# Layer 0 of a graph network: the selections' weights are applied by VectorE, one operation for each group

## The chip, the cores and the metric

The kernel runs on one core of a Trainium2 chip. The metric is the time of one execution on the device in microseconds (us), as the median of three runs. Granted clocks below are TensorE's, as a share of full speed.

## The reference

Two graph convolutions (layer 0 twice, then layer 1 twice), each followed by an expert network; the gathers and sums over the 106,250 edges are made four times. The change acts in the first of them. It is this, with `norm` the weight of an edge:

```python
norm = edge_weight * jax.lax.rsqrt(deg_out[src] * deg_in[dst] + EPS)
def _gcn_layer(x, W, b, src, dst, norm, n_nodes):
    xt = x @ W
    msg = xt[src] * norm[:, None]
    agg = jax.ops.segment_sum(msg, dst, num_segments=n_nodes)
    return jax.nn.relu(agg + b)
```

The kernel's first pass sums the weighted rows first and multiplies the sums by W afterwards.

## The kernel before

The edges, sorted by destination, are cut into 208 groups of 4 x 128. For each group GpSimd issues four indirect DMAs that gather 128 rows of the table each (`gather_edges`, line 684), and VectorE builds a selection SEL of 128 x 512: four 128 x 128 blocks with a one where an edge's destination is a column's node (`place`). In layer 0 VectorE also makes the weights NRM, with a square root on ScalarE in between; ScalarE multiplies each block of SEL by its column of NRM; TensorE multiplies SEL by the rows, and VectorE adds the result to the sums (`add_sums`, line 1689) and raises `s_free`. VectorE goes through the groups in order: the weights run two groups ahead of the sum, the product of degrees three, the selections four. GpSimd may fill a buffer of rows again only once the group that used it is free. In layer 0 the first 38 groups use a ring of 19 buffers, 8 in ROWS and 11 in X, which is not needed then; from group 38 on there are the 8 of ROWS. This excerpt sets that order (RS_ is 8, PX 11, ROUND 19, NGR 208, Q 4, AHEAD 4, NS 5):

```python
def in_x(layer, g):
    return layer == 0 and g < 2 * ROUND and g % ROUND >= RS_

def turn_of(layer, g):
    n = NGR * layer + g
    return n % ROUND + n // ROUND * RS_ if n < 2 * ROUND else n - 2 * PX

def group_of_turn(m):
    return m % RS_ + m // RS_ * ROUND if m < 2 * RS_ else m + 2 * PX

# gather_edges, on GpSimd, ahead of the four DMAs of group g, m = turn_of(layer, g):
if in_x(layer, g):
    if g >= ROUND:
        po.wait_ge(s_free, 4 + g - ROUND + 1)
elif m >= RS_:
    po.wait_ge(s_free, 4 + group_of_turn(m - RS_) + 1)
```

Of the kernel before, what the change touches and what calls it, by code (L numbers as in the profile page):

```python
# [8 lines left out]
P = 128  # L9
# [10 lines left out]
Q = 4  # L20
# [6 lines left out]
NGR = NC // Q  # L27
# [62 lines left out]
def gnn_ffn(nc, x, src, dst, edge_weight, W6, b6, W7, b7, Wp, bp, Wr, br, W1a, b1a, W2a, b2a, gamma, beta,  # L90
            G1, g1, G2, g2, gate_w, gate_b, w1, b1, w2, b2, out):
    f32, i32, u32, i16, bf16 = (mybir.dt.float32, mybir.dt.int32, mybir.dt.uint32, mybir.dt.int16, mybir.dt.bfloat16)
    ALU, ACT, AX, ENG = mybir.AluOpType, mybir.ActivationFunctionType, mybir.AxisListType, mybir.EngineType
# [18 lines left out]
    with ctx:  # L112
        def sb(name, shape, dt=f32):
            return ctx.enter_context(nc.sbuf_tensor(name, shape, dt))

        def sem(name):
            return ctx.enter_context(nc.semaphore(name))
# [8 lines left out]
        NRM = sb("NRM", [P, EC])  # L126
# [95 lines left out]
        SEL = [v[:, k * Q * P:(k + 1) * Q * P] for v, n in ((XIN, 3), (XT, 2)) for k in range(n)]  # L222
# [3 lines left out]
        NS = len(SEL)  # L226
# [96 lines left out]
        s_nm, s_scl = sem("norms_ready"), sem("selection_scaled")  # L323
# [829 lines left out]
        def _(ac):  # L1153
# [24 lines left out]
            for b in range(NBT):  # L1178
# [3 lines left out]
                for j in range(HB - PB):  # L1182
                    k, c = b % 2 * HB + j, HB * b + j
                    last = ac.activation(LOWW[:, k * LOW:(k + 1) * LOW], LO[:, k * LOW:(k + 1) * LOW], ACT.Copy,  # L1184
                                         scale=EW[:, c:c + 1])
# [15 lines left out]
            def roots(g):  # L1201

                h = slice(Q * (g % 4), Q * (g % 4 + 1))
                ac.wait_ge(s_prd, g + 1)
                ac.activation(DRT[:, h], PRD[:, h], ACT.Sqrt, bias=EPSD[:, :]).then_inc(s_dr, 1)  # L1205

            def scale_selection(g):

                ac.wait_ge(s_nm, g + 1)
                for j in range(Q):  # L1210
                    part = SEL[g % NS][:, j * P:(j + 1) * P]
                    last = ac.activation(part, part, ACT.Copy, scale=NRM[:, Q * g + j:Q * g + j + 1])  # L1212
                last.then_inc(s_scl, 1)

            def copy_turned(into, t, n):

                ac.wait_ge(s_tt, NT * n + t + 1)
                ac.activation(into, by_block(slot_f(t, n)), ACT.Copy).then_inc(s_ft, 1)  # L1218

            def copy_early(layer, t):  # L1220
                ac.wait_ge(s_tt, NT * layer + t + 1)
                if t >= 2:
                    ac.wait_ge(s_u5 if layer else s_u2, t - 1)
                ac.activation(early_ft(layer, t), early_f(t), ACT.Copy).then_inc(s_ft, 1)

            def rectify(t):
                ac.wait_ge(s_u2, t + 1)
                if 2 <= t < TAIL + 2:
                    ac.wait_ge(s_stg, NT * TAB2 + t - 1)
                ac.activation(staged(TAB2, t), early_p(t), ACT.Relu).then_inc(s_put, 1)  # L1230

            for g in range(3):
                roots(g)
            for g in range(2):
                scale_selection(g)
            for g in range(NGR):
                if g + 3 < NGR:
                    roots(g + 3)
                if g + 2 < NGR:
                    scale_selection(g + 2)  # L1240
                if g in EARLY:
                    copy_early(0, EARLY[g])
                if g - 2 in EARLY:
                    rectify(EARLY[g - 2])
# [219 lines left out]
        def _(ve):  # L1464
            def settle():

                ve.wait_ge(s_dv, dve.now())
# [158 lines left out]
            def load_window(g):  # L1626
                if g % RS_ == 0:
                    firsts[g // RS_] = first_nodes(g)

            def load_spots(g):  # L1630
                if g % 4 == 0:
                    spots[g // 4] = nc.values_load_multi_w_load_instructions(
                        SPOT[0:1, 2 * g:2 * g + 8], engines=(ENG.DVE,), min_val=0, max_val=NT * D,
                        skip_runtime_bounds_check_because="tiles of nodes")[1]

            def spots_of(g):
                return spots[g // 4][2 * (g % 4):2 * (g % 4) + 2]

            def edges(v, g):
                return v[:, bass.ds(Q * g, Q)]  # L1640

            def quad(v, g):
                return v[:, Q * (g % 4):Q * (g % 4 + 1)]

            def by_edge(v):
                return v.rearrange("p (j a) -> p j a", a=1)
# [4 lines left out]
            def select(into, places):  # L1651

                return ve.tensor_tensor(
                    by_window(into), PLACES[:, 0:W].rearrange("p (a n) -> p a n", a=1).to_broadcast([P, Q, W]),
                    by_edge(places).to_broadcast([P, Q, W]), ALU.is_equal)

            def by_place(v):
                return v.rearrange("p (j n) -> p j n", n=P)

            def place(into, places):  # L1660

                return ve.tensor_tensor(  # L1662
                    by_place(into), PLACES.rearrange("p (a n) -> p a n", a=1).to_broadcast([P, Q, P]),
                    by_edge(places).to_broadcast([P, Q, P]), ALU.is_equal)

            def weight_places(into, g):

                return ve.tensor_tensor(by_place(into), by_place(into), by_edge(edges(NRM, g)).to_broadcast([P, Q, P]),
                                        ALU.mult)

            def number_places():

                step(ve.tensor_copy(PLACES, IOTA[:, :]))  # L1673
                settle()

            def degrees_of(into, chosen, first):

                return ve.tensor_tensor(
                    by_window(into), by_window(chosen),
                    DIB[:, bass.ds(first, W)].rearrange("p (a n) -> p a n", a=1).to_broadcast([P, Q, W]), ALU.mult)  # L1680

            def sum_of(into, weighted):
                return ve.tensor_reduce(into, by_window(weighted), AX.X, ALU.add)
# [21 lines left out]
            def window_of(g):  # L1705
                return firsts[g // RS_][g % RS_]
# [97 lines left out]
            def multiply_degrees(g):  # L1804

                q, dego = slot_of(0, g), DEGO_X if in_x(0, g) else DEGO
                wait_rows(ve, 0, g)
                ve.tensor_tensor(by_edge(quad(PRD, g)), by_edge(quad(DIE, g)),  # L1808
                                 dego[:, q * Q:(q + 1) * Q, D:D + 1], ALU.mult).then_inc(s_prd, 1)
# [6 lines left out]
            def weigh(g):  # L1816

                ve.tensor_tensor(edges(NRM, g), quad(DRI, g), edges(EW, g), ALU.mult).then_inc(s_nm, 1)  # L1818

            def sum_weighted():  # L1820

                number_places()
                for g in range(AHEAD):
                    load_window(g)
                    load_spots(g)
                    step(select(SELD, edges(REL, g)))
                    step(place(SEL[g], edges(DST, g)))
                    settle()
                    step(degrees_of(DEGS, SELD, window_of(g)))
                    settle()  # L1830
                    step(sum_of(quad(DIE, g), DEGS))
                settle()
                for g in range(3):
                    multiply_degrees(g)
                for g in range(2):
                    invert(g)
                settle()
                for g in range(2):
                    weigh(g)

                for g in range(NGR):
                    n = g + AHEAD
                    if g + 3 < NGR:
                        multiply_degrees(g + 3)
                    if g + 2 < NGR:
                        invert(g + 2)
                    spot = spots_of(g)
                    if n < NGR:
                        load_window(n)
                        load_spots(n)  # L1850
                        step(select(SELD, edges(REL, n)))
                    if g + 2 < NGR:
                        settle()
                        weigh(g + 2)
                    if n < NGR:
                        step(degrees_of(DEGS, SELD, window_of(n)))
                        step(place(SEL[n % NS], edges(DST, n)))
                    if not g:
                        ve.wait_ge(s_sz, 2)
                    ve.wait_ge(s_p, g + 1)  # L1860
                    step(add_sums(g % 4, spot))
                    settle()
                    if n < NGR:
                        step(sum_of(quad(DIE, n), DEGS))
                    ve.sem_inc(s_free, 1)
                    settle()
                    if g == RS_:
                        look_for_late_groups()
                wide_groups(0)
# [608 lines left out]
```

## Time and profile before

| | before |
| --- | --- |
| time, median of 3 runs | 5561.19 us (5558.11 to 5563.99) |
| profiled execution: its time, its span | 5566.67 us, 5565.0 us |
| TensorE matmul busy | 3766.7 us (68%) |
| GpSimd busy | 3528.1 us (63%) |
| VectorE busy | 2550.0 us (46%) |
| ScalarE busy | 987.6 us (18%) |
| gathers, L684 on GpSimd | x3240, 3077.0 us busy, 950 ns each |
| scaling of the selections, L1212 on ScalarE | x832, median 386 ns, from 369.9 to 1327.2 us |
| share of the chain that ended last | POOL 42%, PE 18%, issue 14%, DVE 1%, ACT 0% |

Busy time is the sum of an engine's own spans; time in which it only waits or issues is not in it. POOL is GpSimd, DVE VectorE, ACT ScalarE, PE TensorE. The chain that ended last is followed back from the last instruction to what released each step; an engine with a small share of it is mostly not what the end waits for, on average over the kernel. In a line of the timeline the first number is the start and the second the duration, in us; the brackets tell the idle time before it and what ended it.

### The profile page before, as it was taken

The numbers are of one execution on the slowest core, as the hardware profiler recorded it, in microseconds if no ns is written. First come the engines' busy times: TensorE is split into PE (matmuls) and PEld (weight loads), VectorE is DVE, ScalarE is ACT, GpSimd is POOL, SyncE is SP. The second block draws the span as 40 slices with busy tenths as digits, with TensorE's granted clock in tenths as the row PEclk, the third lists the DMA queues.
The fourth block names the chain that finished last, engine by engine and source line by source line (L and its number), as shares of the span: only waits on it lengthen the run. The fifth ranks groups of instructions, "written<-read, shape, count | busy, mean of one in ns | idle before, by whom it ended". The sixth has DMA issues, their size and how long they took to land.

```text
span 5565.0 us, 49219 instructions
## 1 busy us (share of the span) xinstructions
PE 3766.7 (68%) x14733; PEld 2721.4 (49%) x14734; DVE 2550.0 (46%) x6947; ACT 987.6 (18%) x2731; POOL 3528.1 (63%) x3842
## 2 busy tenths in 40 slices
PE   7867666666555555588985665666566666557999
PEld 6755444444333333356754444444444444445666
DVE  7888565665444444444443333333333222224434
ACT  6514333332000000023321100000100000005221
POOL 7757777776777777710017777777677777763232
PEclk9988878787777777799988778777778777778999
DMA  3435444443333333300013333333343333335221
GB/s 90 126 92 157 113 113 114 113 113 102 102 104 105 106 105 105 105 19 30 20 45 107 110 112 111 112 111 112 106 130 116 105 105 105 105 96 192 81 94 55
DMA packets 288448, 562.68 MB, mean 101 GB/s; under 512 B 87123, under 2 KB 174148, under 8 KB 288050
## 3 DMA queue, kind: packets, MB, share of 16 engines
q0 software_dynamic: 168496, 457.67, 28.5%
q1 hardware_dynamic: 112566, 95.01, 5.5%
q10 hardware_dynamic: 7118, 6.83, 0.5%
q8 instruction: 121, 1.98, 0.1%
q14 instruction: 147, 1.20, 0.1%
HBM read 500.53 MB, written 61.72 MB: 101 GB/s over the span
## 4 chain that ended last, share of the span: by engine, by line
POOL 42%; PE 18%; issue 14%; DVE 1%; DMA 1%; ACT 0%; DVEq 0%; SPq 0%; POOLq 0%; ACTq 0%
POOL WORK L684 42%; PE PSA L1140 4%; PE PSA L1126 4%; PE PSA L1036 3%; PE PSA L1052 3%; PE PSA L977 1%; DMA WORK<-tab,SRC 1%; PE PSA L1094 1%; PE PSA L853 1%; PE PSA L989 1%; PE PSA L961 0%; PE PSA L1109 0%; POOL slots_x L755 0%; PE PSA L1024 0%; DVE XIN L2027 0%
## 5 line engine op out<-in xcount | busy, mean ns | idle before, releaser
L684 POOL DMA_INDIRECT WORK<-tab,SRC x3240 | 3077.0, 950 | 1545.8 <-issue 962.8
L853 PE MATMUL PSA<-WORK,XIN 128*128 128x256 f32 x3928 | 1377.9, 513 | 954.2 <-DMA WORK<-tab,SRC 790.4
L1689 DVE TENSOR_TENSOR ACC<-ACC,PSA 64x256 f32 x1664 | 696.1, 418 | 2045.5 <-PE PSA L853 2027.1
L853 PEld LDWEIGHTS PSA<-WORK,XIN 128*128 128x128 f32 x3928 | 962.0, 255 | 1323.6 <-DMA WORK<-tab,SRC 922.7
L853 PE MATMUL PSA<-WORK,XT 128*128 128x256 f32 x2552 | 868.9, 501 | 591.0 <-DMA WORK<-tab,SRC 500.5
L853 PEld LDWEIGHTS PSA<-WORK,XT 128*128 128x128 f32 x2552 | 606.1, 248 | 824.9 <-DMA WORK<-tab,SRC 614.9
L1218 ACT ACTIVATE WORK<-PSA 128x256 f32<-128x256 f32 x98 | 36.9, 379 | 1308.8 <-PE PSA L961 1307.2
L1662 DVE TENSOR_TENSOR XIN<-PSA,DST 128x512 f32<-128x512 f32 x378 | 256.6, 680 | 2.5 <-issue 1.6
L1140 PE MATMUL PSA<-ACC,WORK 128*128 128x256 f32 (+1 forms) x1024 | 230.3, 379 | 0.0
L1126 PE MATMUL PSA<-WORK,ACC 128*128 128x489 f32 (+1 forms) x512 | 213.1, 577 | 0.4 <-ACT WORK L1448 0.4
L1140 PEld LDWEIGHTS PSA<-ACC,WORK 128*128 128x128 f32 (+1 forms) x1024 | 185.7, 185 | 31.4 <-issue 3.5
L724 POOL TENSOR_SCALAR ACC<-IOTA,ACC,EW 128x64 f32<-128x64 int16 x312 | 175.7, 583 | 30.4 <-PE PSA L810 15.5
L810 PE MATMUL PSA<-ACC 128*64 128x98 f32 x1664 | 162.4, 251 | 39.6 <-ACT ACC L1184 33.1
L780 POOL DMA_INDIRECT out_x<-WORK,IDB x64 | 65.1, 1017 | 188.7 <-DVE WORK L2452 174.4
L1205 ACT ACTIVATE DRT<-PRD,EPSD 128x4 f32<-128x4 f32 x208 | 61.6, 297 | 645.2 <-DVE PRD L1808 645.2
L1052 PE MATMUL PSA<-WORK 128*128 128x256 f32 x784 | 175.3, 379 | 0.0
L1036 PE MATMUL PSA<-WORK 128*128 128x448 f32 x448 | 171.9, 545 | 2.8 <-DMA B1S<-in_L_ffn_b 2.8
L810 PEld LDWEIGHTS PSA<-ACC 128*64 128x64 f32 x1664 | 145.8, 138 | 56.4 <-issue 51.3
L1212 ACT ACTIVATE XIN<-XIN,NRM 128x128 f32<-128x128 f32 x504 | 160.8, 390 | 64.7 <-DVE NRM L1818 64.7
L1897 DVE TENSOR_SCALAR XIN<-PSA,DST,NRM 128x128 f32<-128x128 f32 x504 | 170.7, 397 | 1.1 <-DVE PSA L1673 0.8
L1662 DVE TENSOR_TENSOR XT<-PSA,DST 128x512 f32<-128x512 f32 x246 | 167.2, 680 | 0.8 <-issue 0.8
L1535 DVE TENSOR_TENSOR ACC<-PSA,ACC 128x320 f32<-128x320 f32 x208 | 142.7, 729 | 31.5 <-PE PSA L810 28.1
(312 smaller groups left out, 3790.3 us busy)
## 6 DMA issues: line engine op xcount, KB each, us to landing
WORK<-tab,SRC POOLq DMA_INDIRECT x3240
ACC<-in_L_ffn_w SPq DMA_DIRECT2D x16, 1024.0 KB
tab<-WORK SPq DMA_DIRECT2D x98, 128.0 KB, 1.9
slots_x<-FILL SPq DMA_DIRECT2D x4, 2080.0 KB, 23.3
ACC<-slots_x SPq DMA_DIRECT2D x8, 910.0 KB
tab<-ACC SPq DMA_DIRECT2D x49, 128.0 KB, 1.8
WORK<-tab SPq DMA_DIRECT2D x49, 128.0 KB
before_y<-X SPq DMA_DIRECT2D x7, 896.0 KB
```

Of the source, the lines that this page charges most:

```text
L684: po.indirect_dma_start(out=rows[:, 0:width], out_offset=None, in_=tab[:, :], in_offset=bass.IndirectOffsetOnAxis(ap=SRC[:, c:c + 1].bitca ...
L724: last = po.tensor_scalar(LOWW[:, k * LOW:(k + 1) * LOW], IOTA[:, 0:LOW], S_LO[:, c:c + 1], EW[:, c:c + 1], ALU.is_equal, ALU.mult)
L810: last = pe.matmul(hsrc, LOWW[:, k * LOW:(k + 1) * LOW], HI[:, k * HIGH:(k + 1) * HIGH], start=(b == 0 and j == 0), stop=(b == NBT - 1 and ...
L853: last = pe.matmul(PS[h][:, 0:D], chosen[:, j * P:(j + 1) * P], rows[:, 0:D], start=(j == 0), stop=(j == Q - 1))
L1036: last = pe.matmul(PS[q % 4][:, 0:GT // 2], W1S[:, w:w + P], XT0[:, c * GT + hf * (GT // 2):c * GT + (hf + 1) * (GT // 2)], start=(c == 0) ...
L1052: last = pe.matmul(slot_o(t), H0[:, fe * GT + u * P:fe * GT + (u + 1) * P], W2S[:, fe * D:(fe + 1) * D], start=(fe == 0), stop=(fe == 2 * ...
L1126: last = pe.matmul(PS[q % 4][:, 0:hn], W1L[:, w:w + P], XT1[:, c * CAP + h0:c * CAP + h0 + hn], start=(c == 0), stop=(c == KC - 1))
L1140: last = pe.matmul(PS[BK + r % BK][0:rows, 0:D], H1[:, f * CAP + r * P:f * CAP + r * P + rows], W2L[:, (k * FC1 + f) * D:(k * FC1 + f + 1) ...
L1212: last = ac.activation(part, part, ACT.Copy, scale=NRM[:, Q * g + j:Q * g + j + 1])
L1662: return ve.tensor_tensor(by_place(into), PLACES.rearrange("p (a n) -> p a n", a=1).to_broadcast([P, Q, P]), by_edge(places).to_broadcast( ...
L1689: return ve.tensor_tensor(rows, rows, PS[h][half, 0:D], ALU.add)
L1897: last = ve.tensor_scalar(SEL[g % NS][:, j * P:(j + 1) * P], PLACES, DST[:, c:c + 1], NRM[:, c:c + 1], ALU.is_equal, ALU.mult)
```

## The change

ScalarE's `scale_selection` and its calls are taken out. VectorE gets `weigh_selection`, which multiplies the whole selection of a group (128 x 512) by the four columns of weights, spread along the columns, in one operation and in place. It is called for groups 0 and 1 ahead of the loop, and for group g + 2 in step g, behind the placing of group g + 4's selection and ahead of the sum of group g. TensorE waits for the same semaphore, `s_scl`, as before.

```diff
-            def scale_selection(g):
-
-                ac.wait_ge(s_nm, g + 1)
-                for j in range(Q):
-                    part = SEL[g % NS][:, j * P:(j + 1) * P]
-                    last = ac.activation(part, part, ACT.Copy, scale=NRM[:, Q * g + j:Q * g + j + 1])
-                last.then_inc(s_scl, 1)
-
...
             for g in range(3):
                 roots(g)
-            for g in range(2):
-                scale_selection(g)
             for g in range(NGR):
                 if g + 3 < NGR:
                     roots(g + 3)
-                if g + 2 < NGR:
-                    scale_selection(g + 2)
...
+            def weigh_selection(g):
+
+                ve.wait_ge(s_nm, g + 1)
+                weight_places(SEL[g % NS], g).then_inc(s_scl, 1)
+
...
                 for g in range(2):
                     weigh(g)
+                for g in range(2):
+                    weigh_selection(g)
...
                     if n < NGR:
                         step(degrees_of(DEGS, SELD, window_of(n)))
                         step(place(SEL[n % NS], edges(DST, n)))
+                    if g + 2 < NGR:
+                        weigh_selection(g + 2)
                     if not g:
                         ve.wait_ge(s_sz, 2)
                     ve.wait_ge(s_p, g + 1)
                     step(add_sums(g % 4, spot))
```

`weight_places` is there before, for groups that are wider than one selection:

```python
def weight_places(into, g):
    return ve.tensor_tensor(by_place(into), by_place(into), by_edge(edges(NRM, g)).to_broadcast([P, Q, P]), ALU.mult)
```

## Rows read from the trace of the kernel before

**Rows 1.** Busy time by window: VectorE catching up, and later in layer 0.

```profile
core 0: us, PE busy (x) PEld busy (x) DVE busy (x) ACT busy (x) POOL busy (x), PEclk, DMA share, GB/s
480.00:500.00 20.00, 14.83 (x60) 11.43 (x59) 17.47 (x53) 9.67 (x32) 15.13 (x16) 0.91 0.41 115
...
700.00:900.00 200.00, 128.26 (x398) 93.04 (x398) 120.18 (x361) 68.07 (x220) 151.27 (x161) 0.79 0.41 113
```

**Rows 2.** Timeline: group 0's sum on VectorE, and GpSimd's group 19 behind it.

```profile
375.29 0.85 DVE L1689 TENSOR_TENSOR ACC<-ACC,PSA 64x256 f32 x2 [3.31 <-PE PSA L853]
...
376.48 0.95 POOL L684 DMA_INDIRECT WORK<-tab,SRC  x1 [26.25 <-DVEq L1865]
```

**Rows 3.** Timeline: a placing, group 38's sum, and the gather of group 46.

```profile
503.90 0.68 DVE L1662 TENSOR_TENSOR XIN<-PSA,DST 128x512 f32<-128x512 f32 x1
...
504.61 0.85 DVE L1689 TENSOR_TENSOR ACC<-ACC,PSA 64x256 f32 x2
...
511.54 0.95 POOL L684 DMA_INDIRECT WORK<-tab,SRC  x1 [0.30 <-issue]
```

## The prediction

> In most of layer 0 GpSimd's issue of gathers is the bound: four gathers, 5.0 us a group, without a pause, while VectorE is busy for 120 of 200 us [rows 1]. There the change is free. It takes four operations of 0.39 us from ScalarE, which nothing waits for at the end, and gives VectorE one of 128x512, which I price like the placing of the same shape, 0.68 us, or 0.71 us from its start to the next operation's [rows 3].
>
> The start of the layer is different. GpSimd stands still until group 0 is free, and goes on with group 19 at 376.48 [rows 2]. VectorE then works off a backlog of 18 groups with hardly a gap (17.5 of 20 us busy) [rows 1], at (504.61 - 375.29) / 38 = 3.40 us a group [rows 2, 3]. At group 38 the ring shrinks from 19 buffers to 8, so that the gather of group 46 needs group 38 summed. Before, that was so at 505.5 and the gather came at 511.5: 6 us in hand [rows 3]. Now each step takes 3.40 + 0.71 = 4.11 us, still under 5.0, but 38 steps add 27.0 us. The first sum comes about 0.5 us earlier, as the first weighting takes VectorE 0.7 us where ScalarE took 1.3. Group 38 is then free at 505.5 + 27.0 - 0.5 = 532.0, and the gather of group 46 moves from 511.5 to 532.0, by 20.5 us. Behind it VectorE still gains 0.9 us a group on the gathers, so there is no second stall; but GpSimd, the bound, never gets the lost time back, and all that follows shifts. At the layer's end the last weighting saves some 0.6 us. Sum: +20 us.
>
> The strongest way to the other side: gaps of VectorE's queue between operations swallow the new one, the reserve of 6 us nearly holds, and the shorter ends leave 5560 us.
>
> I predict 5581 us, range 5573 to 5587; faster by over 0.2%: 0.03, within 0.2%: 0.11, slower by over 0.2%: 0.86.

## The result and the profile after

The change makes the kernel slower, by more than was forecast.

| | before | after |
| --- | --- | --- |
| time, median | 5561.88 us (10 runs, 5558.11 to 5566.63) | 5589.34 us (9 runs, 5586.86 to 5628.92) |
| ratio after / before, 95% interval | | 1.0056 (1.0039 to 1.0073) |
| profiled execution: its time, its span | 5566.67 us, 5565.0 us | 5585.75 us, 5584.1 us |
| VectorE busy | 2550.0 us | 2674.5 us |
| ScalarE busy | 987.6 us | 722.5 us |
| GpSimd busy | 3528.1 us | 3536.9 us |

The medians differ by 27.5 us. One of the nine runs after lies apart, 5628.92 us at a granted clock of 0.796; the other eight lie within 5586.86 to 5591.11 us, at 0.815 to 0.824. The two profiled executions differ by 19.1 us only: the one of before is 4.8 us above its median and the one of after 3.6 us below its own. What the change does is therefore read inside layer 0, where the shift is 27 us, and not from the two spans.

The windows of the kernel after that answer to [rows 1]; the columns are the same:

```profile
core 0: us, PE busy (x) PEld busy (x) DVE busy (x) ACT busy (x) POOL busy (x), PEclk, DMA share, GB/s
480.00:500.00 20.00, 13.30 (x49) 9.32 (x49) 18.11 (x51) 2.03 (x7) 15.13 (x17) 0.91 0.43 116
700.00:900.00 200.00, 133.29 (x394) 93.42 (x394) 142.45 (x394) 16.56 (x57) 152.09 (x158) 0.78 0.40 112
```

VectorE has 142 us of work in 200 in place of 120 and is still not full. The surprise stands in the POOL column of the second line: 158 instructions in place of 161, for 152.09 us in place of 151.27. GpSimd has no pause there and yet issues fewer gathers.

The start of the layer, from the timeline after; the second and third line answer to [rows 2]:

```profile
370.79 1.29 DVE L1656 TENSOR_TENSOR XIN<-XIN,NRM 128x512 f32<-128x512 f32 x2
...
375.59 0.85 DVE L1677 TENSOR_TENSOR ACC<-ACC,PSA 64x256 f32 x2 [1.25 <-PE PSA L853]
...
376.78 0.95 POOL L684 DMA_INDIRECT WORK<-tab,SRC  x1 [25.61 <-DVEq L1862]
```

The start moved by 0.3 us only. Then the ring's change, again from the timeline after, which answers to [rows 3]: the last gather of group 45, the placing, the weighting and the sum in step 38, and the first gather of group 46.

```profile
511.40 0.95 POOL L684 DMA_INDIRECT WORK<-tab,SRC  x1 [0.30 <-issue]
...
526.57 0.68 DVE L1650 TENSOR_TENSOR XIN<-PSA,DST 128x512 f32<-128x512 f32 x1
527.17 0.68 DVE L1656 TENSOR_TENSOR XIN<-XIN,NRM 128x512 f32<-128x512 f32 x1
527.88 0.85 DVE L1677 TENSOR_TENSOR ACC<-ACC,PSA 64x256 f32 x2
...
529.07 0.94 POOL L684 DMA_INDIRECT WORK<-tab,SRC  x1 [16.72 <-DVEq L1862]
```

There is the forecast stall: GpSimd waits 16.72 us where it otherwise waits 0.30, and what ends the wait is VectorE's queue just behind the sum of group 38. From 511.40 to 529.07 it is 17.66 us from one gather's start to the next, where it is otherwise 1.25, so that the cost is 16.4 us.

The rest is found in single gathers. This is the timeline after in the middle of the layer:

```profile
1010.00 0.94 POOL L684 DMA_INDIRECT WORK<-tab,SRC  x1 [0.30 <-issue]
1010.09 0.68 DVE L1656 TENSOR_TENSOR XT<-XT,NRM 128x512 f32<-128x512 f32 x1
...
1014.58 0.68 DVE L1656 TENSOR_TENSOR XT<-XT,NRM 128x512 f32<-128x512 f32 x1
1015.00 1.08 POOL L684 DMA_INDIRECT WORK<-tab,SRC  x1 [0.30 <-issue]
```

The gather at 1010.00 starts before the weighting and takes 0.94 us. The one at 1015.00 starts inside a weighting that has 0.26 us left, and takes 1.08. The view of one line tells how far this goes, with the least, median and greatest duration in ns, in the stretch from 560 to 1316 us:

```profile
L684 POOL DMA_INDIRECT WORK<-tab,SRC x597: 942/946/1440, 559.4 to 1315.4; - x199
```

In the trace of the kernel before the same view gives

```profile
L684 POOL DMA_INDIRECT WORK<-tab,SRC x605: 942/946/962, 560.3 to 1315.5; - x152
```

These are 8 gathers more; 8 x 1.25 us is 10 us. Over the trace's records of all 832 gathers of layer 0, 121 are longer than 955 ns, by 12.8 us in sum beyond the median of 946 ns; before it was 3, by 0.3 us. Of the 121, 118 start inside a weighting, and their excess is what was left of the weighting at the gather's start, less 0.128 us (standard deviation 0.002 us). Of the gathers that start with more than 0.14 us of a weighting left, 116, every one is longer. The placing, the operation of the same shape that takes one input from PSUM, did nothing of the kind in layer 0 of the kernel before. There 46 gathers started with more than 0.14 us of a placing left, and the longest took 949 ns. This is one of them, with 0.53 us left:

```profile
503.90 0.68 DVE L1662 TENSOR_TENSOR XIN<-PSA,DST 128x512 f32<-128x512 f32 x1
504.05 0.94 POOL L684 DMA_INDIRECT WORK<-tab,SRC  x1 [0.30 <-issue]
```

Last, the end of the layer in GpSimd's timeline after, the last gather of layer 0 and the first of layer 1:

```profile
1349.53 0.97 POOL L684 DMA_INDIRECT WORK<-tab,SRC  x1 [0.30 <-issue]
1368.81 0.95 POOL L684 DMA_INDIRECT WORK<-tab,SRC  x1 [18.31 <-SPq L520]
```

The same two before:

```profile
1320.54 0.94 POOL L684 DMA_INDIRECT WORK<-tab,SRC  x1 [0.30 <-issue]
1341.86 0.94 POOL L684 DMA_INDIRECT WORK<-tab,SRC  x1 [20.38 <-SPq L520]
```

So layer 1's gathers begin 26.95 us later, and the account is: start 0.3, stall 16.4, longer gathers 12.5, and 2.0 less between the two layers; 27.2 us in sum. The longer gathers are 12.8 us less the 0.3 of before.

### The profile page after: what moved, and what is told of

It reads as the page before. It is cut to its first block, busy times and chain, and to the rows that moved or that the text cites. A ratio compares the mean times of both kernels' runs of the same rounds, so it can differ in the third digit from the quotient of the medians.

```text
span 5584.1 us, 48595 instructions
## 1 busy us (share of the span) xinstructions
PE 3793.4 (68%) x14733; PEld 2724.8 (49%) x14734; DVE 2674.5 (48%) x7155; ACT 722.5 (13%) x1899; POOL 3536.9 (63%) x3842
## 4 chain that ended last, share of the span: by engine, by line
POOL 41%; PE 18%; issue 14%; DMA 2%; DVE 1%; ACT 0%; DVEq 0%; SPq 0%; POOLq 0%; ACTq 0%
POOL WORK L684 41%; PE PSA L1140 4%; PE PSA L1126 4%; PE PSA L1036 3%; PE PSA L1052 3%; DMA WORK<-tab,SRC 1%; PE PSA L853 1%; PE PSA L977 1%; PE PSA L989 1%; PE PSA L1094 1%; POOL slots_x L755 1%; PE PSA L961 0%; PE PSA L1109 0%; PE PSA L1024 0%; DVE ACC L1677 0%
## 5 line engine op out<-in xcount | busy, mean ns | idle before, releaser
L853 PE MATMUL PSA<-WORK,XT 128*128 128x256 f32 x2552 | 899.5, 514 | 590.4 <-DMA WORK<-tab,SRC 486.9
L853 PEld LDWEIGHTS PSA<-WORK,XT 128*128 128x128 f32 x2552 | 622.8, 255 | 839.0 <-DMA WORK<-tab,SRC 602.1
L1052 PEld LDWEIGHTS PSA<-WORK 128*128 128x128 f32 x784 | 146.8, 190 | 20.8 <-issue 2.6
```

Of the source, the lines that this page charges most:

```text
L853: last = pe.matmul(PS[h][:, 0:D], chosen[:, j * P:(j + 1) * P], rows[:, 0:D], start=(j == 0), stop=(j == Q - 1))
L1052: last = pe.matmul(slot_o(t), H0[:, fe * GT + u * P:fe * GT + (u + 1) * P], W2S[:, fe * D:(fe + 1) * D], start=(fe == 0), stop=(fe == 2 * ...
```

## The experiments

The four kernels ran on one chip, beside 26 runs of the kernel before with a median of 5563.13 us. All of them start from the kernel after.

### VectorE weights only the groups from 48 on

```diff
+LATE_FROM = 48
...
+                if g + 2 < NGR:
+                    if g + 2 < LATE_FROM:
+                        scale_selection(g + 2)
...
             def weigh_selection(g):
 
+                if g < LATE_FROM:
+                    return
+                if g == LATE_FROM:
+                    ve.wait_ge(s_scl, g)
                 ve.wait_ge(s_nm, g + 1)
```

ScalarE scales groups 0 to 47 as before the change.

> Groups 0 to 47 are scaled by ScalarE as before the change, groups 48 to 207 by VectorE as after it. Theory: the cost has two parts, a stall of 16.4 us ahead of the gather of group 46, and 12.5 us in which VectorE's weightings hold up gathers that start inside them (121 gathers longer than 955 ns, 7 of them before group 48); 2 us come back at the layer's end. Then this kernel has no stall and keeps the second part: long gathers with about 11 us in sum, a time near 5561.9 + 11 - 2 = 5571 us. Rival A, the stall is all that counts and the long gathers are made up elsewhere: 5560 us. Rival B, it is not the early groups that stall GpSimd: the gap ahead of group 46 stays, 5587 us or more.

It took 5574.64 us (10 runs), a ratio of 1.0022 (1.0013 to 1.0032), or 11.5 us more than before. GpSimd's timeline where the stall was, and the longest gather there with the weighting that it starts in:

```profile
511.21 0.94 POOL L685 DMA_INDIRECT WORK<-tab,SRC  x1 [0.30 <-issue]
512.46 0.94 POOL L685 DMA_INDIRECT WORK<-tab,SRC  x1 [0.30 <-issue]
513.70 0.95 POOL L685 DMA_INDIRECT WORK<-tab,SRC  x1 [0.31 <-issue]
...
997.46 0.68 DVE L1671 TENSOR_TENSOR XT<-XT,NRM 128x512 f32<-128x512 f32 x1
997.58 1.38 POOL L685 DMA_INDIRECT WORK<-tab,SRC  x1 [0.30 <-issue]
```

The stall is gone, so the early groups make it. 124 gathers are longer than 955 ns, by 11.4 us in sum, as much as this kernel loses. The stall alone does not explain the change. The time is 3.6 us above the forecast: the kernel before had 1.3 us more on this chip, and of the 2 us expected back at the layer's end only 0.6 came (see below).

### VectorE weights only the groups up to 47

```diff
+EARLY_TO = 48
...
             def weigh_selection(g):
 
+                if g >= EARLY_TO:
+                    return
                 ve.wait_ge(s_nm, g + 1)
```

and ScalarE scales the others as before the change.

> The complement: groups 0 to 47 are weighted by VectorE, groups 48 to 207 scaled by ScalarE. Theory: the stall of 16.4 us ahead of group 46 stays whole, the long gathers shrink to some 1.5 us, nothing comes back at the layer's end: 5561.9 + 0.4 + 16.4 + 1.5 = 5580 us. Rival A, the stall is all of the cost: 5589 us. Rival B, no stall: 5564 us.

It took 5580.23 us (8 runs), a ratio of 1.0029 (1.0019 to 1.0040), 17.1 us more than before. From the timeline and from the view of GpSimd's line, 560 to 1316 us:

```profile
512.27 0.95 POOL L685 DMA_INDIRECT WORK<-tab,SRC  x1 [0.30 <-issue]
529.91 0.95 POOL L685 DMA_INDIRECT WORK<-tab,SRC  x1 [16.70 <-DVEq L1881]
```

```profile
L685 POOL DMA_INDIRECT WORK<-tab,SRC x605: 942/949/959, 559.1 to 1315.7; - x152
```

The stall is the same as after the change to 0.02 us, and behind it GpSimd issues 605 gathers again, as before the change. The two halves cost 11.5 and 17.1 us, 28.6 together, beside 27.5 for the whole change. Each of the two halves' intervals reaches 5 to 6 us to either side, so that the sum says only that nothing large is missing; what each half does is read from its trace.

### The late weightings read their weights from PSUM

```diff
+        NRP = PS[7][:, 256:256 + 4 * Q]
...
+        s_nc = sem("norms_in_psum")
...
                 ve.tensor_tensor(edges(NRM, g), quad(DRI, g), edges(EW, g), ALU.mult).then_inc(s_nm, 1)
+                if g >= LATE_FROM:
+                    if g >= LATE_FROM + 4:
+                        ve.wait_ge(s_scl, g - 3)
+                    ve.tensor_tensor(quad(NRP, g), quad(DRI, g), edges(EW, g), ALU.mult).then_inc(s_nc, 1)
...
-                ve.wait_ge(s_nm, g + 1)
-                weight_places(SEL[g % NS], g).then_inc(s_scl, 1)
+                ve.wait_ge(s_nc, g - LATE_FROM + 1)
+                ve.tensor_tensor(by_place(SEL[g % NS]), by_place(SEL[g % NS]),
+                                 by_edge(quad(NRP, g)).to_broadcast([P, Q, P]), ALU.mult).then_inc(s_scl, 1)
```

on top of the first experiment: ScalarE scales groups 0 to 47.

> As the kernel with groups 48 to 207 on VectorE, but the weighting of these groups reads its weights from PSUM in place of SBUF, so that it has one input in SBUF and not two; VectorE makes the four weights of a group once more, into PSUM, one operation of 128x4. Theory: gathers are held up by the second SBUF input of the weighting. Then the weighting takes 0.68 us as before, starts of gathers still fall into it, and yet no gather is longer than 955 ns beyond the one or two of the kernel before: 5561.9 - 2 = 5560 us. Rival: VectorE's being busier, the semaphores, or the phase lengthen the gathers wherever the operands lie: about 11 us in long gathers and 5571 us.

It took 5562.48 us (10 runs), a ratio of 0.9997 (0.9987 to 1.0006): the loss is gone. From the timeline, and from the view of GpSimd's line over 560 to 1316 us:

```profile
1003.39 0.68 DVE L1836 TENSOR_TENSOR XIN<-XIN,PSA 128x512 f32<-128x512 f32 x1
1003.83 0.95 POOL L687 DMA_INDIRECT WORK<-tab,SRC  x1 [0.30 <-issue]
```

```profile
L687 POOL DMA_INDIRECT WORK<-tab,SRC x604: 942/949/963, 560.3 to 1315.8; - x151
```

The weighting takes the same 0.68 us, and the gather starts inside it with 0.24 us left, but takes 0.95 us, where 0.26 us left made it 1.08 after the change. 126 gathers start with more than 0.14 us of a weighting left; one of them is longer than 955 ns, by 0.01 us. In the first experiment there were 118 such starts, and all 118 were longer. VectorE does even more work than in the first experiment, 547.88 us from 560 to 1316 us where it was 536.25. So it was neither VectorE's load nor the moment that held the gathers, but the weighting's second input in SBUF.

### The weighting ahead of the placing

```diff
                     if n < NGR:
                         step(degrees_of(DEGS, SELD, window_of(n)))
-                        step(place(SEL[n % NS], edges(DST, n)))
                     if g + 2 < NGR:
                         weigh_selection(g + 2)
+                    if n < NGR:
+                        step(place(SEL[n % NS], edges(DST, n)))
```

> The changed kernel with the weighting of group g + 2 ahead of the placing of group g + 4 in place of behind it, 0.6 to 0.7 us earlier in each step; all operations as after. Theory: a gather is held only if it starts inside a weighting, more than 0.13 us before its end. Where VectorE waits for rows, gathers start 0.92 and 2.17 us behind the step's first operation and the weighting now runs from 1.07 to 1.75 us, so that it meets no start; only steps with a gap in VectorE's queue still do. Stall of 16 us as after, long gathers with 1 to 4 us in sum in place of 12.8: 5578 to 5582 us. Rival, the added work of VectorE slows GpSimd whatever its place in the step: 12.8 us in long gathers, 5589 us.

It took 5580.57 us (7 runs), a ratio of 1.0033 (1.0021 to 1.0044), 17.4 us more than before. The stall, and then one step in the middle of the layer:

```profile
511.34 0.95 POOL L684 DMA_INDIRECT WORK<-tab,SRC  x1 [0.30 <-issue]
528.36 0.94 POOL L684 DMA_INDIRECT WORK<-tab,SRC  x1 [16.07 <-DVEq L1863]
...
1017.44 0.95 POOL L684 DMA_INDIRECT WORK<-tab,SRC  x1 [0.31 <-issue]
1017.64 0.68 DVE L1656 TENSOR_TENSOR XIN<-XIN,NRM 128x512 f32<-128x512 f32 x1
1018.24 0.68 DVE L1650 TENSOR_TENSOR XT<-PSA,DST 128x512 f32<-128x512 f32 x1
1018.69 0.94 POOL L684 DMA_INDIRECT WORK<-tab,SRC  x1 [0.30 <-issue]
```

The weighting now lies between two starts, and the gather at 1018.69 starts inside the placing, of the same shape and duration, with one input in PSUM, and is not held. The same operations in another order leave 30 long gathers with 4.1 us in sum, in place of 121 with 12.8. That is just above the 1 to 4 us expected. In this trace 148 gathers start with more than 0.14 us of a placing left, and none is longer than 955 ns. Six of the 30 fall into the first 48 groups, where VectorE is catching up and has no fixed place against GpSimd; of the other 24, 14 belong to groups whose number is a multiple of four, issued in the one step of four in which VectorE's queue pauses between its first operations (0.45 us at 1002.20, 1.07 us at 1022.83), so that the weighting comes later.

### What stays open

From the last gather of layer 0 to the first of layer 1 it was 21.3 us before and 19.3 after. But with VectorE weighting only the groups up to 47, so that ScalarE did the last ones as before the change, it was 19.6, and in the other three experiments, in the order above, 20.7, 19.4 and 19.3. The gap does not go with the engine that does the last weightings, so these 2 us are not shown to be the change's.

## Why the prediction was right in direction and too low in size

The weighting is the operation that the change gives to VectorE: it multiplies a group's selection by the weights, behind the placing, which builds a later group's selection of the same shape. A step is VectorE's work for one group, from one sum to the next. The kernel lost 27.5 us. Of these, 16.4 us are one stall of GpSimd where the ring of buffers for gathered rows shrinks from 19 to 8, and about 12 us are gathers that the weighting holds up one by one. With VectorE weighting only groups 0 to 47 the kernel took 5580.23 us, 17.1 us more than before, with the stall; with VectorE weighting only groups 48 to 207 it took 5574.64 us, 11.5 us more, with the held gathers and no stall; and with the weightings of these late groups reading the weights from PSUM in place of SBUF it took 5562.48 us, no more than before (ratio 0.9987 to 1.0006).

- That GpSimd's issue of gathers bounds layer 0, and that the slack of VectorE disappears in the stretch in which it works off a backlog, was right. Nothing else gave the time back: layer 1's gathers started 26.95 us later.
- The prediction said that the shrinking ring turns this into one stall ahead of the gather of group 46, whose buffer is free once group 38 is summed, and that there is no second one. That was right: in the trace GpSimd waits 16.72 us there, until VectorE has summed group 38, and nowhere behind it in layer 0 more than 0.31 us.
- The stall was put too high. The forecast took a step of VectorE to grow by 0.71 us, the distance from a placing's start to the next operation's. The step grew from 3.40 to 4.01 us, by 0.605 (152.3 us for 38 steps where it was 129.3): the weighting starts 0.60 us behind the placing's start (526.57, 527.17 in the trace after), 0.08 before that one's recorded end, and the 0.71 stands between the weighting and the sum behind it. With the weighting ahead of the placing it was the same, 0.60 us between the two and 0.71 from the second of them to the sum; why the sum keeps the longer distance is not shown. 38 x (0.71 - 0.605) us is 4 us, and the forecast move of that gather was 20.5 us where 17.5 were measured (511.54 to 529.07). The stall is 16.4 of these, as the gather ahead of it came 1.1 us later already, 0.3 by the later start and 0.8 by gathers held before.
- The first sum was forecast 0.5 us earlier. From the first product of degrees to the first sum it was 5.93 us in place of 6.51, as said; but in this trace the product of degrees itself came 0.88 us later, which is not shown to be the change's, and so the first sum came 0.3 us later.
- The step that failed is the sentence that, away from the start of the layer, "the change is free", which put the cost of the weightings there at nothing. It counted VectorE's free time (120 of 200 us busy) and asked only whether the work fits into it, not whether the new operation lengthens the gathers that start beside it. Its price was taken from the placing, of the same shape and with the same 0.68 us, which reads one input from PSUM; the weighting reads both from SBUF. The placing had stood beside layer 0's gathers all along without holding one (before the change 46 gathers there started with more than 0.14 us of a placing left, and the longest took 949 ns, where 942 to 949 is the common length), and was a fair measure of the duration but not of what an operation does to its neighbour. This missing term is 12.5 us of the 27.5. By this account layer 0 would have lost some 15 us without it and not the 20 forecast; the stall that was put too high hid a part of the miss.
- The 0.6 us forecast to come back at the layer's end can't be told: the gap between the two layers' gathers varies by 2 us between the kernels (21.3 us before, 19.3 after), and was 19.6 us also with ScalarE doing the last groups as before.

In the kernel both inputs of `weight_places` lie in SBUF, and the trace of the kernel before shows what such an operation did to gathers, behind layer 0: `add_bias` in layer 1 (line 2002) adds two operands in SBUF, 128x256 in 0.41 us. This is one of them, with a gather that starts 0.39 us before its end:

```profile
1523.49 0.41 DVE L2002 TENSOR_TENSOR X<-X,BC 128x256 f32<-128x256 f32 x1
1523.51 1.21 POOL L684 DMA_INDIRECT WORK<-tab,SRC  x1 [0.30 <-issue]
```

18 gathers started there with more than 0.14 us of such an addition left, and all 18 were longer, 1067 to 1222 ns, by what was left less 0.119 to 0.127 us; the five with 0.13 us or less left took 942 to 947 ns. So the price was to be had from that trace, and for gathers that start inside the operation its size too. After the change it was the same with the weightings: with the weights in SBUF all 116 gathers that started with more than 0.14 us of one left were held, by up to 0.49 us (1440 ns in place of 946), with the weights in PSUM one of 126, by 0.01 us. What it is that the gather waits for is not shown.

## What to carry to other kernels

Here, where GpSimd's issue was the bound, the operation given to VectorE had two prices: its time, to be held against the slack of the tightest stretch (here 6 us in hand at one change of the ring, not the 40% idle of the layer), and its inputs, as two of them in SBUF held GpSimd's gathers by up to 0.49 us each in a stretch in which VectorE was busy for 142 us of 200. One small operand moved to PSUM took the second price away, for one more operation of 128x4 a group, recorded with 0.16 us; the weighting moved ahead of the placing, where 49 gathers started inside it in place of 146, took two thirds of it away. And the new operation did not add the distance that was taken from another pair: measure the distance to the one that it is put behind (here 0.60 us), not one to another kind of operation (0.71 us to the sum).

## What the runs showed of the hardware that was not expected

- In layer 0 after the change the 118 long gathers that started inside a weighting, with both its inputs in SBUF, were longer than the median of 946 ns by what was left of the weighting less 0.128 us (0.122 to 0.132 us, standard deviation 0.002 us). With only the groups from 48 on weighted by VectorE it was 0.127 us, over 120 gathers. Three of the 118, in the timeline after, with 0.62, 0.36 and 0.26 us left, which were longer by 0.49, 0.23 and 0.13:

```profile
1187.15 0.68 DVE L1656 TENSOR_TENSOR XT<-XT,NRM 128x512 f32<-128x512 f32 x1
1187.21 1.44 POOL L684 DMA_INDIRECT WORK<-tab,SRC  x1 [0.30 <-issue]
...
566.62 0.68 DVE L1656 TENSOR_TENSOR XIN<-XIN,NRM 128x512 f32<-128x512 f32 x1
566.94 1.18 POOL L684 DMA_INDIRECT WORK<-tab,SRC  x1 [0.30 <-issue]
...
1014.58 0.68 DVE L1656 TENSOR_TENSOR XT<-XT,NRM 128x512 f32<-128x512 f32 x1
1015.00 1.08 POOL L684 DMA_INDIRECT WORK<-tab,SRC  x1 [0.30 <-issue]
```

The 26 gathers that started with less than 0.13 us left took 942 to 948 ns, so were not held at all. This is one of them, with 0.12 us left:

```profile
1152.51 0.68 DVE L1656 TENSOR_TENSOR XIN<-XIN,NRM 128x512 f32<-128x512 f32 x1
1153.07 0.94 POOL L684 DMA_INDIRECT WORK<-tab,SRC  x1 [0.30 <-issue]
```

What GpSimd does in these 0.13 us no record tells.
- In layer 0 no gather that started ahead of a weighting was held: inside the records of 191 gathers a weighting began, and none of them took longer than 955 ns. 13 gathers after the change started 0.05 to 0.10 us ahead of one and took 942 to 949 ns, as this one:

```profile
1131.53 0.95 POOL L684 DMA_INDIRECT WORK<-tab,SRC  x1 [0.30 <-issue]
1131.58 0.68 DVE L1656 TENSOR_TENSOR XIN<-XIN,NRM 128x512 f32<-128x512 f32 x1
```

In layer 1 of the same trace it was not so with the addition of two operands in SBUF. Five gathers that started 0.01 to 0.30 us ahead of one took 1231 to 1532 ns, and five that started 0.15 to 0.40 us ahead took 942 to 947. This is one of the first five:

```profile
1493.29 1.27 POOL L684 DMA_INDIRECT WORK<-tab,SRC  x1 [0.30 <-issue]
1493.33 0.41 DVE L1999 TENSOR_TENSOR X<-X,BC 128x256 f32<-128x256 f32 x1
```

What decides between the two is not shown.
- No weighting was held by a gather. 191 of the 208 weightings start inside a gather's record and take 680 to 684 ns; of all 208 the view of the tile of weights gives the least, median and greatest duration as

```profile
L1656 DVE TENSOR_TENSOR XIN<-XIN,NRM x126: 680/682/691, 370.8 to 1356.0; 128x512 f32<-128x512 f32 x126
L1656 DVE TENSOR_TENSOR XT<-XT,NRM x82: 680/682/684, 378.6 to 1344.0; 128x512 f32<-128x512 f32 x82
```

- How much was lost hung on the phase. VectorE's step starts when a group's rows have landed (2.8 us behind a gather's start in the median over the trace after), in the middle half of the groups from 60 on 2.87 to 2.97 us behind the start of that group's last gather, so that a gather met the tail of a weighting in most steps: 114 long gathers in the 160 groups from 48 on, 0.1 us each. Moving the weighting to 0.6 us earlier within the step took 8.7 of the 12.8 us away.
